# Transposes in front of the scores and a value product three slots behind, in a fused attention and recurrence kernel

## Chip, cores and metric

One core of a Trainium2 chip, everything in float32. The metric is the device time of one execution in microseconds (us); a lower one is better. The kernel before takes 4328.86 us as the median of 3 runs (4324.22 to 4331.85).

## What is computed

The reference takes an image batch of 8 x 256 x 64 x 64 through one layer. First comes a normalisation over the 256 channels and a halo attention: 8 heads of 32, each block of 8 x 8 = 64 queries looks at a window of 14 x 14 = 196 keys, with relative position terms for rows and columns and a mask at the image's edges. Then a projection, a residual sum, a second normalisation, and a recurrence over 2048 x 2 tokens per image with three gates. Cut to the attention, which is the part that the change touches:

```python
x = x + conv_attention(layernorm_channels(x))
# inside, for each head and block:
attn = einsum('bnqd,bnkd->bnqk', q * SCALE, k) + pos_bias(q, height_rel, width_rel)
attn = softmax(where(mask, finfo.min, attn))
out = einsum('bnqk,bnkd->bnqd', attn, v)      # then w_out, b_out
t = tokens(x)
t = t + recurrence(layernorm(t))
```

## The kernel before

**Two stages.** Up to about 2.65 ms the attention runs, then the recurrence. The change touches the attention only. The attention goes through 64 rows of blocks (8 images of 8 rows). A row has 8 units (`UNITS`); a unit is two blocks of one row with four heads. TensorE (PE) works a row off in 8 slots, one for each unit, in an order that is written out by hand in `slots` (line 648). No compiler reorders anything: each engine runs its list in order, and semaphores hold it.

**A slot on PE.** Slot u of row n has, in this order: `turn_probs` of unit u-2 (line 574, matmuls of line 583: the exponentials are transposed into two PSUM banks), filler work of neighbouring rows, `spread_sums` of unit u-2 (one 128 x 128 transpose, line 594), `scores` of unit u (line 558, matmuls of line 569), and `weigh_values` of unit u-2 (line 596, matmuls of line 610). For u below 2 these units are those of the row before. The filler of slot 0 is `relate` of the next row (position terms, lines 545 and 549). Slot 1 has `keys` of the row after next: the first half (two products) and the first product of the second half. Slot 2 has the other product of `keys`, half of `values`, and `mean1` (line 444, of the row three ahead). Slot 3 has two halves of `values` and `mean2` (line 444, of the row two back). Slots 4 and 5 have `values`, `output`, and `var1` with `var2` (line 449, sixteen products of one column). Slots 6 and 7 have `spread1`, `spread2` (line 456) and `queries`.

**What the other engines do with a unit.** VectorE (DVE) takes the largest score (`largest`, line 1036, straight from PSUM). ScalarE (ACT) then computes four exponentials with their sums (`weigh`, line 883). DVE inverts the sums (`invert_sums`, line 1042), and POOL copies them wide (line 1281). Of the transposed exponentials ACT copies one bank and DVE the other (`keep_turned`, lines 890 and 1048). After each second unit ACT copies the spread sums (`keep_wide`, line 897) and DVE multiplies the value product by them (`keep_result`, line 1054).

**Holds that matter here.** `place_relative` (line 1027) is DVE work in eight jobs that read what `relate` left in two PSUM banks. Job 0 comes in step 0 ahead of `largest`, jobs 1 to 3 come first in step 1, job 4 later in step 1, jobs 5 to 7 first in step 2. The second half of `keys` writes one of these banks and waits until jobs 0 to 3 are done; `mean1` writes the other and waits for all eight:

```python
await_(pe, r_evac, count(n, HEADS, -(HEADS // 2)))   # keys, m == 1, line 512
await_(pe, r_evac, count(n, HEADS, -HEADS))          # mean1, line 463
```

`mean2` writes the same bank as `mean1` and waits until `centre1` (line 988, DVE, step 3) has read what `mean1` left:

```python
await_(pe, xc1_ready, count(n, 1, 6), ROWS)          # mean2, line 468
```

`spread1` in slot 6 waits for POOL's two powers (lines 1270 and 1275), which follow `floor1` and `floor2` on DVE, which follow `var2` on PE. `scale1` and `scale2` (lines 1010 and 1015) are DVE work of steps 6 and 7. `largest` of step u is the last thing of step u on DVE, and `weigh` of step u the last on ACT. `scores` of unit u waits for the exponentials of unit u-1, since there is one buffer for scores. `weigh` of unit u waits, beside the maximum, for transposes of unit u-4. The DMA queue (SP) loads values of the next row once the value products of the row before are done (`load_values`, line 295), behind `store_values` in the same queue.

Of the kernel before, what the change touches and what calls it, by code (L numbers as in the profile page):

```python
# [52 lines left out]
UNITS = NB // 2 * G  # L53
DUOS = NB // 2
# [21 lines left out]
def metaformer(nc, x, wq, wk, wv, wo, b_out, rel_y, rel_x, U, V, bias, ident_d, mean_d, onehot_d, mask_d, out):  # L76
    ctx = ExitStack()
    with ctx:
# [134 lines left out]
        def row(n, off):  # L213
            return n[0], n[1] + off
# [224 lines left out]
        def _(pe):  # L439
# [148 lines left out]
            def spread_sums(n, u):  # L588

                duo, g = divmod(u, G)  # L590
                pe.wait_ge(rc_spread, count(n, UNITS, u + 1))
                if g == 0:
                    await_(pe, o_evac, count(n, DUOS, duo))
                nc.tensor.transpose(ps[:, O_BANK, G * P + P * g:G * P + P * g + P], rcs[u % BUFS], ident).then_inc(rc_wide, 1)
# [35 lines left out]
            def turn_next(n, u):  # L630
                if u >= 2:
                    turn_probs(n, u - 2)
                elif exists(row(n, -1)):
                    turn_probs(row(n, -1), u + UNITS - 2)

            def spread_next(n, u):
                if u >= 2:
                    spread_sums(n, u - 2)
                elif exists(row(n, -1)):
                    spread_sums(row(n, -1), u + UNITS - 2)  # L640

            def weigh_next(n, u):
                if u >= 2:
                    weigh_values(n, u - 2)
                elif exists(row(n, -1)):
                    weigh_values(row(n, -1), u + UNITS - 2)

            def slots(n):

                before, past, after, ahead, far = row(n, -1), row(n, -2), row(n, 1), row(n, 2), row(n, 3)  # L650
                turn_next(n, 0)
                if exists(after):
                    relate(after)
                spread_next(n, 0)
                scores(n, 0)
                weigh_next(n, 0)

                turn_next(n, 1)
                if exists(ahead):
                    keys(ahead, 0)  # L660
                    keys(ahead, 1, range(0, 1))
                spread_next(n, 1)
                scores(n, 1)
                weigh_next(n, 1)

                turn_next(n, 2)
                if exists(ahead):
                    keys(ahead, 1, range(1, 2))
                    values(ahead, 0, range(0, 1))
                if exists(far):  # L670
                    mean1(far)
                spread_next(n, 2)
                scores(n, 2)
                weigh_next(n, 2)

                turn_next(n, 3)
                if exists(ahead):
                    values(ahead, 0, range(1, 2))
                    values(ahead, 1, range(0, 1))
                if exists(past):  # L680
                    mean2(past)
                spread_next(n, 3)
                scores(n, 3)
                weigh_next(n, 3)

                turn_next(n, 4)
                if exists(ahead):
                    values(ahead, 1, range(1, 2))
                if exists(before):
                    output(before, 0)  # L690
                spread_next(n, 4)
                scores(n, 4)
                weigh_next(n, 4)

                turn_next(n, 5)
                if exists(before):
                    output(before, 1)
                if exists(far):
                    var1(far)
                if exists(past):  # L700
                    var2(past)
                spread_next(n, 5)
                scores(n, 5)
                weigh_next(n, 5)

                turn_next(n, 6)
                if exists(far):
                    spread1(far)
                if exists(ahead):
                    queries(ahead, 0)  # L710
                spread_next(n, 6)
                scores(n, 6)
                weigh_next(n, 6)

                turn_next(n, 7)
                if exists(past):
                    spread2(past)
                if exists(ahead):
                    queries(ahead, 1)
                spread_next(n, 7)  # L720
                scores(n, 7)
                weigh_next(n, 7)

# [28 lines left out]
            for n in range(ROWS):  # L752
                slots((0, n))
            end, past = (0, ROWS - 1), (0, ROWS - 2)
            turn_probs(end, UNITS - 2)
            spread_sums(end, UNITS - 2)
            weigh_values(end, UNITS - 2)
            mean2(past)
            turn_probs(end, UNITS - 1)
            spread_sums(end, UNITS - 1)  # L760
            weigh_values(end, UNITS - 1)
            pe.wait_ge(o_evac, DUOS * ROWS)
# [77 lines left out]
        def _(act):  # L840
# [58 lines left out]
            def step(n):  # L899
                before, after, ahead = row(n, -1), row(n, 1), row(n, 2)  # L900
                for u in range(UNITS):
                    if u >= 2:
                        keep_turned(n, u - 2)
                    elif exists(before):
                        keep_turned(before, u + UNITS - 2)
                    if exists(ahead):
                        if u == 2:
                            keep_keys(ahead, 1)
                        if u in (3, 4):
                            keep_values(ahead, u - 3)  # L910
                    if exists(after):
                        place_queries(after, u)
                    if exists(ahead):
                        if u == 1:
                            keep_keys(ahead, 0)
                        if u in (6, 7):
                            keep_queries(ahead, u - 6)
                    if u == 1 and exists(before):
                        keep_wide(before, DUOS - 1)
                    if u in (3, 5, 7):  # L920
                        keep_wide(n, (u - 3) // 2)
                    weigh(n, u)

            keep_keys((0, 0), 0)
# [20 lines left out]
            all_rows(act, step)  # L945
            end = (0, ROWS - 1)
            keep_turned(end, UNITS - 2)
            keep_turned(end, UNITS - 1)
            keep_wide(end, DUOS - 1)

# [27 lines left out]
        def _(dve):  # L978
# [85 lines left out]
            def step(n):  # L1064
                before, past, after, far = row(n, -1), row(n, -2), row(n, 1), row(n, 3)
                for u in range(UNITS):
                    if u == 0 and exists(before):
                        keep_result(before, 2)
                    if u == 1 and exists(after):
                        place_relative(after, range(1, 4))  # L1070
                    if u == 2:
                        if exists(after):
                            place_relative(after, range(5, 8))
                        if exists(before):
                            keep_result(before, 3)
                    if u == 3 and exists(far):
                        centre1(far)
                    if u in (4, 6):
                        keep_result(n, (u - 4) // 2)
                    if u == 4 and exists(past):  # L1080
                        centre2(past)
                    if u in (5, 6) and exists(before):
                        residual(before, u - 5)
                    if u >= 2:
                        keep_turned(n, u - 2)
                    elif exists(before):
                        keep_turned(before, u + UNITS - 2)
                    if u >= 1:
                        invert_sums(n, u - 1)
                    elif exists(before):  # L1090
                        invert_sums(before, UNITS - 1)
                    if u in (0, 1) and exists(after):
                        place_relative(after, range(4 * u, 4 * u + 1))
                    if u == 5:
                        if exists(far):
                            floor1(far)
                        if exists(past):
                            floor2(past)
                    if u == 6 and exists(far):
                        scale1(far)  # L1100
                    if u == 7 and exists(past):
                        scale2(past)
                    largest(n, u)

            for buf in (tn_b, *q_a):
# [19 lines left out]
            scale1((0, 2))  # L1125
            all_rows(dve, step)
            end, past = (0, ROWS - 1), (0, ROWS - 2)
            keep_result(end, 2)
            keep_turned(end, UNITS - 2)
            invert_sums(end, UNITS - 1)  # L1130
            centre2(past)
            keep_turned(end, UNITS - 1)
            keep_result(end, 3)
# [339 lines left out]
```

## Time and profile before

| what | value |
|---|---|
| profiled execution | 4327.29 us |
| its span, first to last instruction | 4325.4 us |
| median of 3 runs | 4328.86 us |
| TensorE busy in the span | 4146.9 us (96%) |
| ScalarE busy | 2747.9 us (64%) |
| VectorE busy | 2373.2 us (55%) |
| GpSimd busy | 1182.7 us (27%) |
| mean granted TensorE clock | 0.990 |

The busy time of an engine is a sum over both stages. A matmul's end is modelled, so some of what counts as busy on TensorE is a wait: where a group of matmuls is followed by another, the distance between two starts tells more than the printed durations. Where the idle time ahead of an instruction is printed, the engine and line behind the arrow are what released it.

### The profile page before, as it was taken

What the parts mean: (1) busy time and instruction counts of PE and PEld (TensorE: products, weight loads), DVE (VectorE), ACT (ScalarE), POOL (GpSimd) and SP (SyncE); (2) the same over time, 40 slices, a digit from 0 to 9 for tenths busy, and PEclk for the clock granted to TensorE, in tenths of its full rate; (3) what the DMA queues carried; (4) which work ended last, traced back from release to release, by engine and by line L of the source; (5) the groups of instructions that cost most, each with busy time, mean ns of one, the idle gap of its engine ahead of it and who ended that gap; (6) DMA issues with size and microseconds to landing.
All of it is one profiled execution on the core that took longest, in us unless ns stands there. A gap on an engine that the chain in (4) does not pass through costs nothing. (4 is left out here: it accounts for less than half of the span.)

```text
span 4325.4 us, 149851 instructions
## 1 busy us (share of the span) xinstructions
PE 4146.9 (96%) x56768; PEld 3173.9 (73%) x56768; DVE 2373.2 (55%) x4057; ACT 2747.9 (64%) x8055; POOL 1182.7 (27%) x1165
## 2 busy tenths in 40 slices
PE   7999999999999999999999997999999999999998
PEld 4666666666666666666666664999999999999997
DVE  4666666666666666666666665333333333333433
ACT  4777777777777777777777775444444444444443
POOL 2323323323233233233232322001222222222221
PEclk9999999999999999999999998999999999999999
DMA  4455555555555555555555555201022022022000
GB/s 151 134 140 137 144 140 135 150 132 143 139 138 142 141 138 147 139 136 147 139 138 140 138 139 144 117 0 78 19 97 116 0 116 116 0 116 102 15 39 40
DMA packets 737159, 485.15 MB, mean 112 GB/s; under 512 B 548842, under 2 KB 682730, under 8 KB 733164
## 3 DMA queue, kind: packets, MB, share of 16 engines
q1 hardware_dynamic: 736748, 478.67, 39.9%
q8 instruction: 380, 6.23, 0.6%
q14 instruction: 31, 0.25, 0.0%
HBM read 310.00 MB, written 168.57 MB: 111 GB/s over the span
## 5 line engine op out<-in xcount | busy, mean ns | idle before, releaser
L961 ACT ACTIVATE arena<-ps,gate_bias 128x128 f32<-128x128 f32 x1824 | 570.8, 364 | 864.9 <-PE ps L796 864.9
L883 ACT ACTIVATE arena<-ps,arena 128x196 f32<-128x196 f32 x2048 | 841.4, 423 | 379.1 <-PE ps L583 281.7
L796 PEld LDWEIGHTS ps<-arena 128*128 128x128 f32 x7296 | 862.3, 192 | 18.1 <-DVE arena L1182 1.8
L796 PE MATMUL ps<-arena 128*128 128x128 f32 x7296 | 863.8, 275 | 1.9 <-DVE arena L1182 1.6
L787 PE MATMUL ps<-arena 128*128 128x256 f32 x3648 | 840.1, 380 | 4.0 <-issue 4.0
L498 PE MATMUL ps<-arena 128*128 128x512 f32 x1536 | 764.2, 617 | 14.7 <-DVE arena L1027 11.4
L1036 DVE TENSOR_REDUCE arena<-ps 128x4 f32<-128x784 f32 x512 | 498.9, 974 | 462.1 <-PE ps L569 456.6
L787 PEld LDWEIGHTS ps<-arena 128*128 128x128 f32 x3648 | 671.7, 191 | 83.5 <-issue 4.4
L1281 POOL COPY arena<-arena 128x128 f32<-128x128 f32 x512 | 150.4, 294 | 1696.9 <-DVE arena L1042 1692.7
L1174 DVE TENSOR_TENSOR arena<-arena 128x256 f32<-128x256 f32 x304 | 129.3, 425 | 836.1 <-ACT arena L961 836.1
L873 ACT ACTIVATE arena<-arena 32x512 f32<-32x512 f32 x512 | 577.6, 1128 | 9.4
L569 PE MATMUL ps<-arena 64*64 64x196 f32 x8192 | 462.0, 338 | 16.7 <-ACT arena L883 10.8
L498 PEld LDWEIGHTS ps<-arena 128*128 128x128 f32 x1536 | 268.5, 193 | 239.4 <-issue 220.4
L569 PEld LDWEIGHTS ps<-arena 64*64 64x64 f32 x8192 | 267.9, 132 | 232.3 <-issue 206.7
L1339 POOL TENSOR_TENSOR arena<-arena 128x1024 f32<-128x1024 f32 x64 | 190.2, 2972 | 873.7 <-DVE arena L1182 873.7
L883 ACT ACTIVATION_READ_ACCUMULATOR arena<-ps,arena 128x1 f32 x2048 | 415.0, 203 | 0.0
L1027 DVE TENSOR_TENSOR arena<-ps,arena 32x512 f32<-32x512 f32 x512 | 352.1, 688 | 75.1 <-PE ps L549 60.9
L610 PEld LDWEIGHTS ps<-arena 98*32 98x32 f32 x16384 | 254.7, 110 | 163.2 <-issue 157.7
L1048 DVE COPY arena<-ps 98x512 f32<-98x512 f32 x512 | 349.9, 683 | 19.6 <-PE ps L583 17.5
L610 PE MATMUL ps<-arena 98*32 98x64 f32 x16384 | 339.8, 222 | 14.8 <-issue 9.6
L583 PE MATMUL ps<-arena 64*98 64x64 f32 x8192 | 340.6, 223 | 7.3 <-issue 6.4
L890 ACT ACTIVATE arena<-ps 98x512 f32<-98x512 f32 x512 | 310.7, 607 | 5.0 <-PE ps L583 5.0
(73 smaller groups left out, 4286.5 us busy)
## 6 DMA issues: line engine op xcount, KB each, us to landing
arena<-v_scratch SPq DMA_DIRECT2D x1024, 98.0 KB
arena<-in_x SPq DMA_DIRECT2D x128, 512.0 KB, 4.5
arena<-k_scratch SPq DMA_DIRECT2D x256, 225.5 KB, 3.9
arena<-tn_scratch SPq DMA_DIRECT2D x9, 4096.0 KB, 21.4
k_scratch<-arena SPq DMA_DIRECT2D x64, 512.0 KB, 4.6
v_scratch<-arena SPq DMA_DIRECT2D x64, 512.0 KB, 4.5
t_scratch<-arena SPq DMA_DIRECT2D x256, 128.0 KB, 4.3
tn_scratch<-arena SPq DMA_DIRECT2D x256, 128.0 KB, 4.2
```

The lines of the kernel that those rows point to most:

```text
L498: last = mm(ps[:, bank, :], w[:, kt, m * P:(m + 1) * P], rhs(kt), start=(kt == 0), stop=(kt == G - 1), skip_group_check=True)
L569: last = mm(ps[Q * par:Q * par + Q, S_BANK + hl, 256 * a:256 * a + KEYS], q_a[n[1] % 2][dims, pair, i, Q * hl:Q * hl + Q], keys_of(k_line[ ...
L583: last = nc.tensor.transpose(ps[0:KH, PT_BANK + par, lo:lo + Q], probs[u % BUFS][rows, s, KH * kh:KH * kh + KH], ident[rows, rows])
L610: last = mm(ps[D * j:D * j + D, O_BANK, lo:lo + Q], v_t[n[1] % 2][0:KH, 2 * duo + par, kh, D * h:D * h + D], p_t[u % 2][0:KH, par, kh, slo ...
L787: mm(dst[:, m], w_u[:, k, kt, P * m:P * m + P], src[:, kt], start=(m == 0 and kt == 0), stop=False, skip_group_check=True)
L796: last = mm(ps[:, 3 * (r // 2 % 2) + k, lo:lo + COLS], w_h[:, k, kt, P * m:P * m + P], prev[:, kt, :], start=False, stop=(m == G - 1 and k ...
L873: copy(dst.rearrange("p (x o) q -> p o x q", o=2), q_b[n[1] % 2][lo:lo + D, g, :].rearrange("p (o q x) -> p o x q", q=Q, o=2), ACT.Copy)\
L883: last = copy(probs[u % BUFS][:, s, :], ps[:, S_BANK + s // 2, 256 * (s % 2):256 * (s % 2) + KEYS], ACT.Exp, bias=nmx[u % BUFS][:, s:s + 1 ...
L961: last = nc.scalar.activation(gate[k][:, COLS * m:COLS * m + COLS], ps[:, 3 * (r // 2 % 2) + k, COLS * (G * (r % 2) + m):COLS * (G * (r % ...
L1027: tt(to_all[to:to + D, :, a, odd::2, Q * hl:Q * hl + Q], ps[lo:lo + D, (MISC_A, STAT_BANK)[a], :].rearrange("p (g q x) -> p g x q", g=G, x ...
L1036: nc.vector.tensor_reduce(nmx[u % BUFS], s, AX_X, ALU.max, negate=True).then_inc(mx_ready, 1)
L1048: cp(p_t[u % 2][0:KH, 1].rearrange("p h l q -> p (h l q)"), ps[0:KH, PT_BANK + 1, :]).then_inc(pt1_evac, 1)
```

## The change

In every slot `turn_probs` of unit u-2 moves from the front of the slot to a place directly ahead of `scores`. `spread_sums` and `weigh_values` handle unit u-3 in place of u-2. On ACT `keep_turned` moves behind the copies of keys, values and queries and `place_queries`, and `keep_wide` moves from steps 1, 3, 5, 7 to steps 0, 2, 4, 6. On DVE `keep_turned` becomes the last thing ahead of `largest`, and `keep_result` moves from steps 0, 2, 4, 6 to steps 1, 3, 5, 7. What is computed, and every buffer, stays.

```diff
             def spread_next(n, u):
-                if u >= 2:
-                    spread_sums(n, u - 2)
+                if u >= 3:
+                    spread_sums(n, u - 3)
                 elif exists(row(n, -1)):
-                    spread_sums(row(n, -1), u + UNITS - 2)
+                    spread_sums(row(n, -1), u + UNITS - 3)
...
             def weigh_next(n, u):
-                if u >= 2:
-                    weigh_values(n, u - 2)
+                if u >= 3:
+                    weigh_values(n, u - 3)
...
-                turn_next(n, 1)
                 if exists(ahead):
                     keys(ahead, 0)
                     keys(ahead, 1, range(0, 1))
                 spread_next(n, 1)
+                turn_next(n, 1)
                 scores(n, 1)
                 weigh_next(n, 1)
...
             (ScalarE, step)
-                    if u >= 2:
-                        keep_turned(n, u - 2)
-                    elif exists(before):
-                        keep_turned(before, u + UNITS - 2)
                     if exists(ahead):
...
-                    if u == 1 and exists(before):
-                        keep_wide(before, DUOS - 1)
-                    if u in (3, 5, 7):
-                        keep_wide(n, (u - 3) // 2)
+                    if u >= 2:
+                        keep_turned(n, u - 2)
+                    elif exists(before):
+                        keep_turned(before, u + UNITS - 2)
+                    if u in (0, 2) and exists(before):
+                        keep_wide(before, 2 + u // 2)
+                    if u in (4, 6):
+                        keep_wide(n, (u - 4) // 2)
                     weigh(n, u)
...
             (VectorE, step)
-                    if u == 0 and exists(before):
-                        keep_result(before, 2)
                     if u == 1 and exists(after):
                         place_relative(after, range(1, 4))
-                    if u == 2:
-                        if exists(after):
-                            place_relative(after, range(5, 8))
-                        if exists(before):
-                            keep_result(before, 3)
+                    if u == 2 and exists(after):
+                        place_relative(after, range(5, 8))
+                    if u in (1, 3) and exists(before):
+                        keep_result(before, 2 + u // 2)
+                    if u in (5, 7):
+                        keep_result(n, (u - 5) // 2)
                     if u == 3 and exists(far):
                         centre1(far)
-                    if u in (4, 6):
-                        keep_result(n, (u - 4) // 2)
...
                     if u == 7 and exists(past):
                         scale2(past)
+                    if u >= 2:
+                        keep_turned(n, u - 2)
+                    elif exists(before):
+                        keep_turned(before, u + UNITS - 2)
                     largest(n, u)
```

The other slots change as slot 1 does, and the work after the last row is put in the same order.

## Rows read from the trace of the kernel before

**Rows 1.** TensorE's waits from 45 to 2460 us: total, times, longest.

```profile
PE ps L549 <- issue: 25.5, 28, 1.7
PE ps L444 <- DVE arena L1027: 17.1, 60, 0.9
PE ps L456 <- POOL arena L1275: 15.8, 50, 0.3
PE ps L498 <- DVE arena L1027: 11.1, 35, 1.4
```

**Rows 2.** TensorE's timeline, slots 1 to 3: start, us, line, count [idle before].

```profile
1005.31 0.89 PE L569 MATMUL ps<-arena 64*64 64x196 f32 x16
...
1006.72 0.66 PE L583 MATMUL ps<-arena 64*98 64x64 f32 x16
1007.31 1.98 PE L498 MATMUL ps<-arena 128*128 128x512 f32 x4
1009.56 1.10 PE L498 MATMUL ps<-arena 128*128 128x512 f32 x2 [0.27 <-DVE arena L1027]
...
1010.70 0.89 PE L569 MATMUL ps<-arena 64*64 64x196 f32 x16
...
1014.95 1.10 PE L444 MATMUL ps<-arena 128*128 128x512 f32 x2 [0.27 <-DVE arena L1027]
...
1016.08 0.89 PE L569 MATMUL ps<-arena 64*64 64x196 f32 x16
...
1018.08 1.99 PE L524 MATMUL ps<-arena 128*128 128x256 f32 x8
1019.91 1.02 PE L444 MATMUL ps<-arena 128*128 128x512 f32 x2
...
1020.97 0.90 PE L569 MATMUL ps<-arena 64*64 64x196 f32 x16
```

**Rows 3.** VectorE's timeline, steps 0 to 1 and 3 to 4.

```profile
1006.27 0.97 DVE L1036 TENSOR_REDUCE arena<-ps 128x4 f32<-128x784 f32 x1 [0.30 <-PE ps L569]
1007.28 2.13 DVE L1027 TENSOR_TENSOR arena<-ps,arena 32x512 f32<-32x512 f32 x3
...
1023.01 0.42 DVE L1054 TENSOR_TENSOR arena<-ps,arena 128x256 f32<-128x256 f32 x1
1023.35 1.21 DVE L993 TENSOR_TENSOR arena<-arena,ps 128x1024 f32<-128x1024 f32 x1
```

**Rows 4.** ScalarE's timeline, the copy of the spread sums in step 3.

```profile
1022.59 0.38 ACT L897 ACTIVATE arena<-ps 128x256 f32<-128x256 f32 x1 [0.54 <-PE ps L610]
```

**Rows 5.** VectorE's timeline, steps 6 and 7.

```profile
1037.33 0.97 DVE L1036 TENSOR_REDUCE arena<-ps 128x4 f32<-128x784 f32 x1 [0.47 <-PE ps L569]
...
1040.40 1.22 DVE L1015 TENSOR_TENSOR arena<-arena,ps 128x1024 f32<-128x1024 f32 x1
1041.73 0.97 DVE L1036 TENSOR_REDUCE arena<-ps 128x4 f32<-128x784 f32 x1
```

**Rows 6.** TensorE's timeline, `var1` of slot 5 to the spread of slot 6.

```profile
1029.66 1.84 PE L449 MATMUL ps<-arena 128*128 128x1 f32 x16
...
1036.16 0.27 PE L594 MATMUL ps<-arena 128*128 128x128 f32 x1
```

**Rows 7.** The same stretch of TensorE's timeline in another row of blocks.

```profile
1277.06 1.84 PE L449 MATMUL ps<-arena 128*128 128x1 f32 x16
...
1284.84 0.27 PE L594 MATMUL ps<-arena 128*128 128x128 f32 x1
```

**Rows 8.** Windows: us, busy (count) of PE, PEld, DVE, ACT, POOL, granted clock, DMA, GB/s.

```profile
1281.00:1284.00 3.00, 3.00 (x15) 1.81 (x12) 2.80 (x5) 2.88 (x11) 1.77 (x3) 0.50 0.31 97
```

**Rows 9.** Timeline, weight loads and matmuls of `relate`, right behind a group of transposes.

```profile
1001.36 1.02 PEld L545 LDWEIGHTS ps<-arena 64*64 64x64 f32 x64
1001.37 1.16 PE L545 MATMUL ps<-arena 64*64 64x64 f32 x64
```

**Rows 10.** Costliest groups on the page: the exponentials and what ended ScalarE's idle time.

```profile
L883 ACT ACTIVATE arena<-ps,arena 128x196 f32<-128x196 f32 x2048 | 841.4, 423 | 379.1 <-PE ps L583 281.7
```

More of the change, by code:

```diff
@@ L636, in spread_next @@
             def spread_next(n, u):
-                if u >= 2:
-                    spread_sums(n, u - 2)
+                if u >= 3:
+                    spread_sums(n, u - 3)
                 elif exists(row(n, -1)):
-                    spread_sums(row(n, -1), u + UNITS - 2)
+                    spread_sums(row(n, -1), u + UNITS - 3)
             def weigh_next(n, u):
-                if u >= 2:
-                    weigh_values(n, u - 2)
+                if u >= 3:
+                    weigh_values(n, u - 3)
                 elif exists(row(n, -1)):
-                    weigh_values(row(n, -1), u + UNITS - 2)
+                    weigh_values(row(n, -1), u + UNITS - 3)
             def slots(n):
                 before, past, after, ahead, far = row(n, -1), row(n, -2), row(n, 1), row(n, 2), row(n, 3)
-                turn_next(n, 0)
                 if exists(after):
@@ L654, in slots @@
                 spread_next(n, 0)
+                turn_next(n, 0)
                 scores(n, 0)
                 weigh_next(n, 0)
-                turn_next(n, 1)
                 if exists(ahead):
@@ L662, in slots @@
                 spread_next(n, 1)
+                turn_next(n, 1)
                 scores(n, 1)
                 weigh_next(n, 1)
-                turn_next(n, 2)
                 if exists(ahead):
@@ L672, in slots @@
                 spread_next(n, 2)
+                turn_next(n, 2)
                 scores(n, 2)
                 weigh_next(n, 2)
-                turn_next(n, 3)
                 if exists(ahead):
@@ L682, in slots @@
                 spread_next(n, 3)
+                turn_next(n, 3)
                 scores(n, 3)
                 weigh_next(n, 3)
-                turn_next(n, 4)
                 if exists(ahead):
@@ L691, in slots @@
                 spread_next(n, 4)
+                turn_next(n, 4)
                 scores(n, 4)
                 weigh_next(n, 4)
-                turn_next(n, 5)
                 if exists(before):
@@ L702, in slots @@
                 spread_next(n, 5)
+                turn_next(n, 5)
                 scores(n, 5)
                 weigh_next(n, 5)
-                turn_next(n, 6)
                 if exists(far):
@@ L711, in slots @@
                 spread_next(n, 6)
+                turn_next(n, 6)
                 scores(n, 6)
                 weigh_next(n, 6)
-                turn_next(n, 7)
                 if exists(past):
@@ L720, in slots @@
                 spread_next(n, 7)
+                turn_next(n, 7)
                 scores(n, 7)
@@ L754, in _ @@
             end, past = (0, ROWS - 1), (0, ROWS - 2)
+            spread_sums(end, UNITS - 3)
             turn_probs(end, UNITS - 2)
+            weigh_values(end, UNITS - 3)
+            mean2(past)
             spread_sums(end, UNITS - 2)
+            turn_probs(end, UNITS - 1)
             weigh_values(end, UNITS - 2)
-            mean2(past)
-            turn_probs(end, UNITS - 1)
             spread_sums(end, UNITS - 1)
@@ L947, in _ @@
             keep_turned(end, UNITS - 2)
+            keep_wide(end, DUOS - 2)
             keep_turned(end, UNITS - 1)
@@ L1083, in step @@
                         residual(before, u - 5)
[L1084 to L1087, printed above, removed]
                     if u >= 1:
@@ L1127, in _ @@
             end, past = (0, ROWS - 1), (0, ROWS - 2)
-            keep_result(end, 2)
             keep_turned(end, UNITS - 2)
             invert_sums(end, UNITS - 1)
+            keep_result(end, 2)
             centre2(past)
```

## The prediction
> **What bounds the kernel now.** I read the page first: TensorE is busy for 96% of the span, and no other engine passes 64%. Then TensorE's waits in the attention stage. There is no wait for the copies of transposed exponentials, which the change gives more room. What stands there is about one instruction gap per row of blocks ("issue"), and three waits of DVE and POOL, all below a microsecond [rows 1]. The page names the transposes as what ended 281.7 us of ScalarE's idle time ahead of the exponentials [rows 10]. That is a coincidence of times: by the code the exponentials of a unit need only transposes of four units earlier, and the maximum of their own unit. TensorE has no wait for exponentials in [rows 1]. So the change removes no wait that costs anything; what matters is the order on TensorE. For that I read its timeline by distances between starts.
>
> Scores and value product together take 1.41 us (1005.31 to 1006.72), the transposes 0.59 (to 1007.31), a filler of four 512-column or eight 256-column products 1.83 (1018.08 to 1019.91) [rows 2]. So in slot 1 TensorE could start the second half of `keys` 1.41 + 0.59 + 1.83 = 3.83 us after the scores began. It starts 4.25 after (1009.56), a true wait of 0.42, of which the row prints 0.27. What it waits for is on DVE: the maximum starts 0.96 us after the scores, three jobs of `place_relative` start at 1007.28 and end at 1009.41, and TensorE goes on 0.15 later [rows 3]. In slot 2 the distance from the scores (1010.70) to `mean1` (1014.95) is 4.25 again [rows 2], by the same chain with the last three jobs; such a wait was counted 60 times [rows 1].
>
> **The change, part by part.** Instructions are neither added nor removed: transposes, scores, products, copies and their waiting instructions are the same in number, and so are DMAs. Only distances change.
>
> *Slot 2.* The DVE chain starts at the scores and stays 4.25 us long, since its jobs stay first in step 2. TensorE's own way from the scores to `mean1` loses the transposes, 3.83 - 0.59 = 3.24, so the wait grows from 0.42 to 1.01. The transposes come after `mean1`, when nothing is left that they could cover. The slot grows by 0.59. Rows of blocks with such a slot: 61. Term: 61 x 0.59 = 36 us.
>
> *Slot 1, with slot 0.* The same holds for `keys`: + 0.59. Two things disturb it. First, an instruction gap (25.5 us in 28 cases, 0.91 each [rows 1]) behind the first scores would lie under the longer wait at no cost; where it stands ahead of them, it changes nothing. Second, DVE now copies transposes behind `scale2` in step 7. The maximum of unit 7 can start no sooner than 1040.40 + 1.22 + 0.60 - 0.09 = 1042.13 in place of 1041.73 (0.09 is the overlap of neighbours, 0.60 the copy's share; estimates from [rows 5]). From one such maximum to the first reciprocal behind its exponentials are some 3 us (1037.33 to just before 1040.40 [rows 5]), then one job and one copy, 0.6 to 0.7 each, stand in front of the next maximum. That is about 0.5 us late, unless a gap holds the scores back as well. So a row of blocks gains 0 (gap under the wait) to 1.1 us (no gap at all). I take 0.5, since both extremes need a gap at one certain place. Term: 62 x 0.5 = 31 us, bounds 0 and 68.
>
> *Slot 3.* `mean2` needs `centre1`, and `keep_result` now stands ahead of that on DVE. What this costs is seen in step 3 to 4 of the kernel before, where the same sequence runs: scores at 1020.97 [rows 2], the copy of spread sums on ACT at 1022.59 [rows 4], `keep_result` at 1023.01, a centring of the same size at 1023.35 for 1.21 [rows 3]. So `centre1` ends 3.59 after the scores, and with 0.15 for the release TensorE may go on at 3.74. It is there at 3.24: a new wait of 0.50. A two-matmul mean behind a wait takes 1.13 to the next scores' start (14.95 to 16.08) instead of 1.06 (19.91 to 20.97) [rows 2]. Before, `mean2` began at 3.83 with no wait. The slot grows by 3.74 + 1.13 + 0.59 - 4.89 = 0.57. Term: 59 x 0.57 = 34 us; if the copy on ACT comes earlier, the wait is 0.1, so the lower bound is 6 us.
>
> *Slots 4 to 7.* The transposes go from one side of the filler to the other, and no producer ends so late. From `var2` over DVE and POOL to `spread1` TensorE's way holds spread, transposes, scores and value product before and after, so that wait (15.8 us in all [rows 1]) stays.
>
> *The queues.* ACT keeps its work per row of blocks; its copy of transposes now waits for transposes issued just ahead of the scores, and runs under scores and maximum. SP: `load_values` can be released one slot later, but it is queued behind `store_values`, which waits for slot 4 anyway, so it costs nothing; without that cover it would be one slot (about 5 us) out of a whole row's time for loading. POOL's wide copy has a slot more. After the last row the order changes within waits: 0, bounds -2 and +2.
>
> *Change of matmul groups.* There are as many changes of tile shape per slot as before. Transposes beside scores do not occur before. Nearest is `relate` behind transposes: its first weight load starts 0.01 us ahead of its matmul, not under the transposes [rows 9]. I take 0, with bounds of 0 and -0.08 per slot (1.10 against 1.02 for a group whose first load is exposed or not [rows 2]), or -40 us in 504 slots.
>
> The Trainium skill, "TensorE: Matmul & The Clock Gate", Part 2, says that TensorE pulls a weight load ahead of running matmuls where their row groups do not conflict. By that rule the loads of the scores would run under the transposes, and the whole sum would be smaller by that bound.
>
> *The clock.* In a few places the granted clock falls to half, 1.2 GHz: 0.50 in the window from 1281 to 1284 [rows 8]. The engine had run sixteen one-column products, a spread, scores, a value product and transposes. This stretch then takes 7.78 us [rows 7] in place of 6.50 [rows 6]: 1.28. I count 8 such places in the attention. The change alters what stands in this stretch and adds waits elsewhere. Bounds: 10 us less (none left) and 79 us more (one in each of 62 rows). I take as many again, 8 x 1.28 = 10 us, nearer to what the rows show than to the far end.
>
> **Sum.** 36 + 31 + 34 + 10 = 111 us on the profiled execution's 4327.3 (span 4325.4 and 1.9 around it), which is 1.6 below the median of the runs shown. That gives 4438.
>
> **The rivals.**
> 1. *The clock falls in each row of blocks.* For it: longer waits and transposes where a value product was. Against it: each row of blocks has waits of 0.4 us now, and the mean granted clock of the whole execution is 0.990. 4327 + 101 + 79 = 4507. Chance 0.09.
> 2. *Weight loads of the scores run under the transposes.* For it: both use halves of the array. Against it: [rows 9]. 4438 - 40 = 4398. Chance 0.08. It is the skill's rule named above, priced from rows.
> 3. *Only slot 2 grows in full.* Gaps lie under the wait of slot 1 and `centre1` comes early: 4327 + 36 + 6 + 10 + 10 = about 4389 (10 for what is left of slot 1). For it: gaps occur about once per row. Against it: the timeline of step 3 to 4. Chance 0.07.
> 4. *Faster: transposes and scores overlap as matmuls,* not only in their loads. The place is the border between the two groups in each slot; from 111 / 504 = 0.22 us per slot on it decides. At half of the 0.59 it is 4438 - 149 = 4289. For it: different banks, both on halves of the array. Against it: [rows 9], where 64-row groups meet, shows no such thing. Chance 0.05.
> 5. *Nothing changes,* because the lost cover is made up by an overlap of 0.2: 0.03.
>
> **How the numbers follow.** My forecast has 0.68. A difference below 0.2% (9 us) cannot be told from none here. Slower holds the forecast and rivals 1 to 3, 0.92 less a little for a mix: 0.91. Faster 0.05, same 0.04. The range reaches from rival 3, 4389, to 4490, which takes in half of the clock's upper bound and the upper bound of slot 1; outside are the rest of rival 1, rivals 4 and 5.
>
> **What would show it.** In the new trace the wait of `mean1` on `place_relative` should be 0.6 longer (printed 0.85 or so), that of the second `keys` product likewise where no gap precedes it, and `mean2` should have a new wait of about 0.35 printed on `centre1`. Slots 1, 2 and 3 should be near 5.9, 5.97 and 5.46 us, slots 4, 5 and 6 unchanged. The maximum of unit 7 should start about 1.4 us after its scores. I am wrong if the transposes' 0.59 shrinks ahead of the scores, if those three waits do not grow, or if half-clock windows are frequent.

## The result

The changed kernel takes 4428.51 us (median of 4 runs, 4420.97 to 4429.80) beside 4326.54 us for the kernel before: a ratio of 1.0233, 95% interval 1.0217 to 1.0250. The forecast was 4438 us with a range of 4389 to 4490. The spans of the two profiled executions are 4427.6 and 4325.4 us, 102.2 apart.

The profile after, first TensorE's waits in the attention (total, times, longest), which answer to [rows 1]:

```profile
PE ps L444 <- DVE arena L1030: 51.6, 60, 1.4
PE ps L498 <- DVE arena L1030: 49.1, 55, 1.6
PE ps L549 <- issue: 28.8, 27, 3.1
PE ps L444 <- issue: 18.4, 57, 0.4
PE ps L456 <- POOL arena L1275: 17.6, 55, 0.3
```

`place_relative` is line 1030 now. Its two waits have grown from 17.1 and 11.1 us to 51.6 and 49.1, and `mean2` has a wait that was not there, 57 times. The wait of `spread1` has stayed at 0.32 each.

TensorE's timeline in slots 1 to 3 of one row of blocks, and the scores of unit 7 further on (start, us, line, count), beside [rows 2]:

```profile
1036.25 1.35 PE L569 MATMUL ps<-arena 64*64 64x196 f32 x16
...
1040.95 1.10 PE L498 MATMUL ps<-arena 128*128 128x512 f32 x2 [0.84 <-DVE arena L1030]
...
1042.66 0.89 PE L569 MATMUL ps<-arena 64*64 64x196 f32 x16
...
1044.07 1.12 PE L498 MATMUL ps<-arena 128*128 128x512 f32 x2
1045.04 1.03 PE L524 MATMUL ps<-arena 128*128 128x256 f32 x4
1046.91 1.10 PE L444 MATMUL ps<-arena 128*128 128x512 f32 x2 [0.85 <-DVE arena L1030]
...
1048.05 0.65 PE L583 MATMUL ps<-arena 64*98 64x64 f32 x16
1048.63 0.89 PE L569 MATMUL ps<-arena 64*64 64x196 f32 x16
...
1050.04 1.99 PE L524 MATMUL ps<-arena 128*128 128x256 f32 x8
1052.33 1.10 PE L444 MATMUL ps<-arena 128*128 128x512 f32 x2 [0.29 <-issue]
...
1053.47 0.65 PE L583 MATMUL ps<-arena 64*98 64x64 f32 x16
1054.05 0.89 PE L569 MATMUL ps<-arena 64*64 64x196 f32 x16
...
1073.85 0.90 PE L569 MATMUL ps<-arena 64*64 64x196 f32 x16
```

From the scores of unit 1 (1042.66) to `mean1` (1046.91) are 4.25 us, exactly as before. The filler in between ends early, and the transposes come after the wait (1048.05), where they lengthen the slot to 5.97. In slot 3 `mean2` starts 3.70 us after its scores. In slot 1 the second half of `keys` (1040.95) waits for VectorE as well, and starts 4.70 us after its scores (1036.25), where [rows 2] have 4.25.

VectorE's timeline of the same row of blocks, beside [rows 3] and [rows 5]:

```profile
1037.06 0.69 DVE L1051 COPY arena<-ps 98x512 f32<-98x512 f32 x1
1037.67 0.96 DVE L1039 TENSOR_REDUCE arena<-ps 128x4 f32<-128x784 f32 x1
...
1049.59 0.97 DVE L1039 TENSOR_REDUCE arena<-ps 128x4 f32<-128x784 f32 x1
1050.67 0.42 DVE L1057 TENSOR_TENSOR arena<-ps,arena 128x256 f32<-128x256 f32 x1
1051.02 1.21 DVE L991 TENSOR_TENSOR arena<-arena,ps 128x1024 f32<-128x1024 f32 x1
...
1075.27 0.96 DVE L1039 TENSOR_REDUCE arena<-ps 128x4 f32<-128x784 f32 x1
```

The copy of results (line 1057) stands ahead of `centre1` (line 991), which ends at 1052.23; `mean2` starts 0.10 later, although the profile puts this wait down to "issue". The maximum of unit 7 (1075.27) starts 1.42 us after its scores (1073.85), where the kernel before had 0.96. The maximum of unit 0 (1037.67) is late by as much, 1.42 us after its scores (1036.25), directly behind the copy of transposes (line 1051).

The group of exponentials on the page, beside [rows 10]:

```profile
L885 ACT ACTIVATE arena<-ps,arena 128x196 f32<-128x196 f32 x2048 | 840.1, 422 | 338.8 <-DVE arena L1039 315.1
```

The same idle time is now put down to the maximum. The transposes that the page named before are out of it, and the total has fallen only from 379.1 to 338.8 us: in the kernel before they had ended at about the same moment as the maximum.

The mean distance between starts of scores tells where the time went. "Slot k" runs from the scores of unit k-1 to those of unit k; the means are over the rows of blocks whose slots all have their filler, 55 to 59 of the 64 in each profiled execution, from TensorE's timeline, in us.

| kernel | slot 0 | 1 | 2 | 3 | 4 | 5 | 6 | 7 | row | median us |
|---|---|---|---|---|---|---|---|---|---|---|
| before | 5.12 | 5.71 | 5.38 | 4.90 | 4.88 | 5.76 | 4.89 | 4.41 | 41.05 | 4326.5 |
| changed | 5.32 | 6.21 | 5.97 | 5.44 | 4.88 | 5.75 | 4.76 | 4.40 | 42.74 | 4428.5 |
| e1_front_123 | 5.21 | 5.77 | 5.38 | 4.89 | 4.88 | 5.75 | 4.83 | 4.40 | 41.12 | 4326.5 |
| e2_front_all | 5.42 | 5.92 | 5.38 | 4.89 | 4.98 | 5.76 | 4.83 | 4.53 | 41.72 | 4368.5 |
| e3_lag_two | 6.33 | 6.42 | 5.97 | 5.18 | 5.08 | 5.88 | 4.92 | 4.93 | 44.70 | 4567.3 |
| e4_centre_first | 5.34 | 6.19 | 5.97 | 4.89 | 4.88 | 5.75 | 4.81 | 4.40 | 42.22 | 4394.9 |
| e6_jobs_before | 5.18 | 5.48 | 4.88 | 4.92 | 4.90 | 5.76 | 4.85 | 4.40 | 40.37 | 4288.3 |
| e7_jobs_spread | 5.17 | 5.58 | 4.88 | 5.14 | 4.89 | 5.76 | 4.60 | 4.41 | 40.42 | 4286.9 |
| e8_jobs_centre | 5.42 | 5.96 | 5.25 | 4.89 | 4.88 | 5.76 | 4.83 | 4.40 | 41.39 | 4335.1 |

The experiments' ratios below are to the kernel before, timed on the same chip (4330.77 us beside e1 to e4, 4327.88 beside e6 to e8).

### The profile page after: what moved, and what is told of

It is laid out like the page before. It is cut to its first block and busy times, and to the rows that moved or that the text cites. A ratio compares the mean times of both kernels' runs of the same rounds, so it can differ in the third digit from the quotient of the medians.

```text
span 4427.6 us, 149879 instructions
## 1 busy us (share of the span) xinstructions
PE 4156.5 (94%) x56768; PEld 3163.5 (71%) x56768; DVE 2389.7 (54%) x4057; ACT 2779.5 (63%) x8055; POOL 1181.6 (27%) x1165
## 5 line engine op out<-in xcount | busy, mean ns | idle before, releaser
L885 ACT ACTIVATE arena<-ps,arena 128x196 f32<-128x196 f32 x2048 | 840.1, 422 | 338.8 <-DVE arena L1039 315.1
L569 PE MATMUL ps<-arena 64*64 64x196 f32 x8192 | 464.3, 340 | 14.7 <-ACT arena L885 7.2
L583 PEld LDWEIGHTS ps<-arena 64*98 64x98 f32 x8192 | 265.0, 125 | 208.2 <-issue 193.0
L892 ACT ACTIVATE arena<-ps 98x512 f32<-98x512 f32 x512 | 301.8, 589 | 147.7 <-PE ps L583 143.1
```

Source lines behind the costliest of these rows:

```text
L569: last = mm(ps[Q * par:Q * par + Q, S_BANK + hl, 256 * a:256 * a + KEYS], q_a[n[1] % 2][dims, pair, i, Q * hl:Q * hl + Q], keys_of(k_line[ ...
L583: last = nc.tensor.transpose(ps[0:KH, PT_BANK + par, lo:lo + Q], probs[u % BUFS][rows, s, KH * kh:KH * kh + KH], ident[rows, rows])
L885: last = copy(probs[u % BUFS][:, s, :], ps[:, S_BANK + s // 2, 256 * (s % 2):256 * (s % 2) + KEYS], ACT.Exp, bias=nmx[u % BUFS][:, s:s + 1 ...
```

## Experiments

The theory: the transposes used to cover part of three waits on VectorE, and no longer do. The rival: the third slot of lag, with its moved copies, is what costs.

**e1: transposes of slots 1 to 3 back in front of the filler.**

```diff
@@ changed kernel, slots 1, 2 and 3 @@
+                turn_next(n, 1)
                 if exists(ahead):
                     keys(ahead, 0)
                     keys(ahead, 1, range(0, 1))
                 spread_next(n, 1)
-                turn_next(n, 1)
                 scores(n, 1)
```

> The changed kernel with the transposes of slots 1, 2 and 3 put back in front of the filler; the lag of three slots and all copies stay as changed. Theory (the transposes covered the waits of keys, mean1 and mean2): slots 1 to 3 fall from 5.97, 5.97 and 5.44 us to about 5.4, 5.4 and 4.9, some 98 us in all, so about 4330 us. Rival (the third slot of lag, with its moved copies, is what costs): within 15 us of the changed kernel's 4428.

Measured: 4326.51 us, ratio 0.9986 (0.9973 to 1.0000). Slots 1 to 3 are back at 5.77, 5.38 and 4.89 us, and the two waits nearly so:

```profile
PE ps L444 <- DVE arena L1030: 17.6, 62, 0.9
PE ps L498 <- DVE arena L1030: 16.7, 47, 1.4
```

Three moved groups in eight carry the whole loss. With the order of e1 the third slot of lag costs nothing.

**e2: transposes of all slots back in front, lag of three kept.** The edit of e1 in all eight slots.

> The lag of three slots alone: transposes of all eight slots back in front of the filler, copies as changed. Theory: 4330 us as with slots 1 to 3 alone if the order in the other slots is free. If the order of transposes and value product around slot 5 is what took the half-clock stretches away, some 8 of them come back, slot 6 is 4.9 us on average in place of 4.76, and the time is 4338. Rival (lag costs): 4428.

Measured: 4368.50 us, ratio 1.0079 (1.0052 to 1.0105). Neither expectation holds. Slots 0, 1, 4 and 7 are longer than in e1 by 0.21, 0.15, 0.10 and 0.13 us. The profile shows a wait that I had not thought of, first as a sum, then in one slot:

```profile
PE ps L583 <- ACT arena L892: 33.6, 66, 1.0
```

```profile
1015.37 0.60 ACT L892 ACTIVATE arena<-ps 98x512 f32<-98x512 f32 x1
...
1016.26 0.65 PE L583 MATMUL ps<-arena 64*98 64x64 f32 x16 [0.45 <-ACT arena L892]
```

Transposes write the two PSUM banks from which ScalarE (line 892) and VectorE still copy those of the unit before. The change moved these copies late into their steps, which suits transposes directly ahead of the scores. With transposes at the front, the copies are too late. So the two halves of the change belong together: the place of the transposes and that of the copies.

**e3: transposes ahead of the scores, lag of two.** The core of the edit; copies of sums and results are back in their old steps.

```diff
@@ changed kernel, weigh_next; spread_next alike @@
-                if u >= 3:
-                    weigh_values(n, u - 3)
+                if u >= 2:
+                    weigh_values(n, u - 2)
```

> The transposes in front of the scores alone, with a lag of two slots as before and the copies of sums and results in their old steps. Theory: besides the waits of slots 1 to 3 the value product now waits for copies of transposes issued one group earlier: at least 0.1 us in a slot, about 1 us in slots 6 and 7 where the copies stand behind other work; 4480 to 4560 us. Rival (lag costs): below 4428, near 4330.

Measured: 4567.34 us, ratio 1.0551 (1.0525 to 1.0576), a little past the upper end. The extra is not where I had put it: beside the changed kernel slot 0 is longer by 1.01 us, slot 7 by 0.53 and slot 6 by 0.16. TensorE's waits, and one slot:

```profile
PE ps L610 <- ACT arena L890: 58.3, 115, 1.0
...
PE ps L610 <- DVE arena L1048: 13.1, 63, 0.5
```

```profile
1000.22 0.66 PE L583 MATMUL ps<-arena 64*98 64x64 f32 x16
...
1001.51 0.60 ACT L890 ACTIVATE arena<-ps 98x512 f32<-98x512 f32 x1
...
1002.17 0.65 PE L610 MATMUL ps<-arena 98*32 98x64 f32 x32 [0.47 <-ACT arena L890]
```

The value product starts 0.06 us after the copy of its own transposes. That is what the third slot of lag, with the copies that it moves, buys once the transposes stand late: without it the move would cost 237 us, with it 102.

**e4: `centre1` ahead of the copy of results in step 3.**

```diff
@@ changed kernel, VectorE, step @@
-                    if u in (1, 3) and exists(before):
-                        keep_result(before, 2 + u // 2)
+                    if u == 1 and exists(before):
+                        keep_result(before, 2)
...
                     if u == 3 and exists(far):
                         centre1(far)
+                    if u == 3 and exists(before):
+                        keep_result(before, 3)
```

> The changed kernel with centre1 ahead of the copy of results in step 3 of VectorE. Theory (mean2 waits for centre1, which the copy of results holds up): mean2 starts about 3.35 us after its scores in place of 3.7, slot 3 falls from 5.44 to about 5.05 us, 4405 us. Rival (the wait ahead of mean2 is a gap of instruction supply, as the profile prints it): slot 3 stays at 5.44, 4428 us.

Measured: 4394.93 us, ratio 1.0146 (1.0124 to 1.0167). Slot 3 falls by 0.55 to 4.89, more than I expected. TensorE's timeline of that slot:

```profile
1037.21 0.90 PE L569 MATMUL ps<-arena 64*64 64x196 f32 x16
...
1038.62 1.99 PE L524 MATMUL ps<-arena 128*128 128x256 f32 x8
1040.45 1.02 PE L444 MATMUL ps<-arena 128*128 128x512 f32 x2
...
1042.09 0.89 PE L569 MATMUL ps<-arena 64*64 64x196 f32 x16
```

`mean2` starts 3.24 us after the scores, with no wait left. So the 57 waits printed as "issue" were waits for `centre1`, and they were worth 34 us (4428.5 to 4394.9). In e1 slot 3 was back at 4.89 us too, with the copy of results still ahead of `centre1`: the loss of slot 3 needs both moves together.

**e6: the kernel before, with jobs of `place_relative` drawn forward.** If these waits are real time, shortening the chain should make the kernel before faster.

```diff
@@ kernel before, VectorE, step @@
-                        place_relative(after, range(1, 4))
+                        place_relative(after, range(2, 4))
...
-                            place_relative(after, range(5, 8))
+                            place_relative(after, range(6, 8))
...
-                        place_relative(after, range(4 * u, 4 * u + 1))
+                        place_relative(after, range(4 * u, 4 * u + 2))
```

> The kernel before with one job of place_relative drawn forward in each of two steps: jobs 0 and 1 ahead of the first maximum, 2 and 3 behind it, 4 and 5 at the end of step 1, 6 and 7 first in step 2. Theory (the waits of keys and mean1 end with the last of three jobs): the DVE chain from the scores is 0.7 us shorter, mean1 starts 3.83 us after its scores with no wait, slots 1 and 2 lose about 0.3 and 0.4 us; 4290 us. Rival (these waits are ended by something else): 4328.

Measured: 4288.34 us, ratio 0.9909 (0.9881 to 0.9936), as expected. One slot 2 of it:

```profile
1035.68 0.89 PE L569 MATMUL ps<-arena 64*64 64x196 f32 x16
...
1039.49 1.02 PE L444 MATMUL ps<-arena 128*128 128x512 f32 x2
```

`mean1` starts 3.81 us after the scores without a wait. This version beats both kernels.

**e7: besides, `spread1` behind the queries of slot 6.** The edit of e6, and in slot 6 the two calls change places.

> As the kernel before with jobs drawn forward, and spread1 behind the queries of slot 6, so that the powers on POOL end under them. Theory: slot 6 loses its wait of 0.39 us besides; 4267 us. Rival (scale1 comes late and holds the maximum of unit 6 and what follows): no better than jobs alone.

Measured: 4286.91 us, ratio 0.9904 (0.9884 to 0.9924), no better than e6. Slot 6 did lose 0.25 us (4.85 to 4.60), but slots 1 and 3 gained 0.10 and 0.22. In TensorE's waits stands one on loads of values, which was 4.9 us in 3 cases in e6:

```profile
PE ps L610 <- DMA arena<-v_scratch: 10.8, 8, 2.1
```

That is 6 of the some 15 us which slot 6 had won (0.25 x 59). TensorE's timeline shows more of it in slot 3. Seven rows of blocks have such a wait there, and their slots take 5.46 to 8.74 us; in the three longest the granted clock is at half right behind the wait. Beyond 4.88 us each, these seven make 14.7 us, where e6 has two that make 1.6. Whether the edit or chance brought these waits is not shown: the four runs of e7 spread over 15 us, those of e6 over 21. My rival, a late `scale1`, is not shown either, since slot 7 is unchanged.

**e8: the changed kernel with e4 and e6 together.**

> The changed kernel with centre1 first and the jobs drawn forward. Theory: 33 us back from centre1 as measured; slot 2 loses 0.7 us; slot 1 only 0.2, since the second job and the copy of transposes stand ahead of the first maximum; 4340 us. Rival (the lag costs by itself): 4395 less at most 20.

Measured: 4335.12 us, ratio 1.0022 (1.0012 to 1.0032). Slot 2 falls by 0.72 against e4 and slot 1 by 0.23. Of the 102 us all but some 7 are gone with two edits on VectorE alone, while the transposes stay ahead of the scores.

**e9: the changed kernel once more.**

> The changed kernel once more, for the clock. If the order around slot 5 keeps the clock up, no row of blocks has a slot 6 of about 6 us again; if the missing half-clock stretches were chance, several rows have one, as 2 and 3 had with the same order in two other kernels.

Measured: 4427.42 us in its one run. Three rows of blocks have a slot 6 of 6.03 us, where the first execution of the changed kernel had none. By the granted clock, stretches at half in the attention (from 110 to 2600 us) were 1 and 5 in these two executions, 8 in the kernel before, 7 in e1, 6 in e2, 5 in e4, 9 in e6, 15 in e7, 7 in e8 and 18 in e3.

## Why the prediction was right, and where it was off

- **What bounds the kernel: right.** The order on TensorE against three chains of VectorE decided. [rows 10] were rightly read as a coincidence: the exponentials' idle time moved with the maximum, not with the transposes.
- **Slot 2: right.** + 0.59 us forecast, 0.59 measured; 36 us in both. The printed wait is 0.85 as forecast.
- **Slots 1 and 0: mis-sized.** Forecast 0.5 us, measured 0.50 + 0.20 = 0.70, so some 43 us in place of 31. Slots 0 and 1 of e1 together are 0.15 above those of the kernel before, so some 0.55 belongs to the moved transposes of slot 1 and the rest to the late maximum of unit 7, which is there as forecast (1.42 us). I had let instruction gaps hide more of the 0.59 than they did: no full row of the changed kernel has a slot 1 under 5.95 us, where 30 of 59 rows before have 5.4 or less. The late maximum shows where slot 0 has no gap (under 4.55 us): slot 1 then takes 6.35 us or more in the changed kernel (15 rows), and 5.83 or more in e1, which keeps the moved copies (18 rows).
- **Slot 3: right in mechanism and size.** Forecast 0.57, measured 0.54; `mean2` starts 3.73 us after its scores on average, for which I had 3.74. e4 shows that `centre1` behind the copy of results is what it waits for. I expected its printed wait to be 0.35 on `centre1`; it is 0.29 on "issue".
- **Slots 4 to 7 and the wait of `spread1`: unchanged, as forecast** (medians 4.88, 5.75, 4.76 and 4.40).
- **Borders of matmul groups: taken at 0, right.** The scores' weight loads behind the transposes do not start early. The weight loads of the changed kernel around 1048 us:

```profile
1048.05 0.51 PEld L583 LDWEIGHTS ps<-arena 64*98 64x98 f32 x16 [0.49 <-issue]
1048.63 0.54 PEld L569 LDWEIGHTS ps<-arena 64*64 64x64 f32 x16
```

  The loads of line 569 start at 1048.63, as its first matmul does. At all 510 borders of transposes and scores in this trace the first load starts at most 0.03 us ahead of its matmul, and the scores start 0.58 us after the transposes (median), as the group behind the transposes did before. The Trainium skill, "TensorE: Matmul & The Clock Gate", Part 2, has loads pulled ahead where row groups do not conflict; here transposes and scores both use both halves of the rows, and no load was pulled ahead. The Trainium skill, "TensorEngine Tiling (Array Packing)", Key Properties, says that a change of tiling mode drains the engine. The trace agrees as far as this border shows it: from 64 x 98 to 64 x 64 tiles no load starts under the matmuls of the group before.
- **The clock: the step that failed.** I took 10 us more for as many half-clock stretches again. There were fewer: slot 6 lost 0.13 us, some 8 us in all. The second execution shows that this count varies by itself, so I should have given it no sign; whether the new order of groups matters is not settled.

Term by term: 43 + 36 + 32 - 8 = 103 us against 102.2 between the spans; the forecast was 31 + 36 + 34 + 10 = 111. That the sum came so near is in part luck: 12 us too little for slots 1 and 0 stand against 18 too much for the clock. And the upper end of the range, 4490, holds half of the clock's upper bound or the upper bound of slot 1, each by itself; both together would be some 4505.

## What to carry to other kernels

Before a group of work is moved on the engine that bounds a kernel, look at which wait it stands in front of: work ahead of a wait is partly free, the same work behind it is paid in full. Such waits are best measured between starts, from the event that begins the chain of the other engine, since that distance (4.25 us here) does not change when the filler does, as long as that chain ends last. And where a chain of another engine ends last, draw its jobs forward into that engine's idle time, as e6 did for some 40 us.

## What the runs showed of the hardware beside that

- The releaser that a profile names can be wrong in both directions: 281.7 us were put down to transposes for which, by the code, those exponentials did not wait, and 18.4 us to "issue" that were a wait for VectorE.
- Half-clock stretches are no fixed property of a kernel: two executions of the same kernel had 1 and 5 of them in the attention.
- The gaps of "issue" on TensorE stand at regular places. Take those of more than 0.5 us between 110 and 2500 us, 47 in the kernel before and 43 in the changed one, and count all of TensorE's instructions in the trace, waits included: in the ten traces 398 of the 402 distances from one such gap to the next are a multiple of 256 instructions, within 3. What makes the gaps, and which of these places get one, is not shown; but where they can fall against a wait is a matter of counting, which my term for slot 1 left to chance.
